# A LayerNorm that centres onto token partitions: squares summed and rows scaled on ScalarE, turned back on TensorE, with a new order of all operations

**Trace summary.** How to read it: one execution, slowest core, us unless ns; L and a number is a source line. 1 busy time by engine, 2 the same in 40 slices (tenths; PEclk the granted TensorE clock), 3 DMA queues, 4 the chain that set the end, 5 groups by cost and what they waited for, 6 DMA issues and landing times.

```text
span 452.1 us, 6513 instructions
## 1 busy us (share of the span) xinstructions
PE 340.4 (75%) x2400; PEld 221.6 (49%) x2400; DVE 292.6 (65%) x626; ACT 217.3 (48%) x473; POOL 150.4 (33%) x102
## 2 busy tenths in 40 slices
PE   1557578889788988898899889979978866574235
PEld 0532243655565665566465655646554544563013
DVE  5017337158668968986887779887896566536421
ACT  1221055475555567547754865675476563123010
POOL 6110100110645072516234550714355060406220
PEclk9965569599989999999999999899999995678555
DMA  8423112010610331050105111500400400040000
GB/s 247 179 70 93 27 35 60 1 36 12 151 27 13 76 91 36 1 128 15 36 14 117 29 32 27 126 4 1 116 3 1 108 9 1 1 106 22 12 1 12
DMA packets 23696, 23.46 MB, mean 52 GB/s; under 512 B 3568, under 2 KB 21360, under 8 KB 23536
## 3 DMA queue, kind: packets, MB, share of 16 engines
q1 hardware_dynamic: 23520, 19.57, 17.5%
q10 hardware_dynamic: 144, 3.47, 1.9%
HBM read 14.51 MB, written 2.10 MB: 37 GB/s over the span
## 4 chain that ended last, share of the span: by engine, by line
PE 47%; DVE 24%; issue 15%; ACT 7%; POOL 6%; POOLq 0%; ACTq 0%; DVEq 0%
DVE mixed L895 4%; DVE top L830 4%; PE o_bank L378 4%; PE r_one L371 4%; PE h_sum L463 3%; PE r_two L371 3%; DVE mixed L904 3%; PE r_two L518 2%; PE a_even L430 2%; PE a_odd L407 2%; PE o_bank L567 2%; PE h_even L451 2%; PE a_odd L430 2%; PE h_sum L504 2%; DVE st L926 2%
## 5 line engine op out<-in xcount | busy, mean ns | idle before, releaser
L791 POOL TENSOR_TENSOR hrs<-hvar,mhalf 128x32 f32<-128x32 f32 x8 | 44.0, 5494 | 39.7 <-DVE hvar L949 39.7
L830 DVE TENSOR_REDUCE top<-a_even 128x2 f32<-128x512 f32 x64 | 44.1, 689 | 14.2 <-PE a_odd L430 7.4
L644 ACT ACTIVATE probs<-h_even 128x512 f32<-128x512 f32 x64 | 38.2, 596 | 24.7 <-PE h_odd L451 21.3
L830 DVE TENSOR_REDUCE top<-a_odd 128x2 f32<-128x512 f32 x64 | 43.8, 684 | 1.8 <-PE a_even L430 1.4
L926 DVE TENSOR_TENSOR_SCAN st<-dec_rep,v_rep 128x1024 f32<-128x1024 f32 x16 | 38.1, 2379 | 5.5 <-POOL v_rep L783 4.4
L644 ACT ACTIVATE probs<-h_odd 128x512 f32<-128x512 f32 x64 | 38.2, 597 | 5.8 <-PE h_odd L451 4.5
L784 POOL TENSOR_TENSOR v_rep<-v_rep,rk 128x1016 f32<-128x1016 f32 x16 | 37.4, 2338 | 0.0
L463 PE MATMUL h_sum<-probs,v_pad 128*32 128x256 f32 x512 | 34.1, 385 | 0.0
L430 PE MATMUL a_even<-k_stack,q_stack 62*128 62x256 bf16 x128 | 26.6, 291 | 4.0 <-DVE top L830 3.2
L430 PE MATMUL a_odd<-k_stack,q_stack 62*128 62x256 bf16 x128 | 26.7, 292 | 3.2 <-DVE top L830 3.0
L451 PE MATMUL h_even<-q_stack,k_stack 64*128 64x256 bf16 x128 | 25.0, 276 | 4.9 <-ACT probs L644 4.9
(11 more groups left out here) (160 smaller groups left out, 794.3 us busy)
## 6 DMA issues: line engine op xcount, KB each, us to landing
v_rep<-values SPq DMA_DIRECT2D x16, 511.5 KB, 5.4
W<-in_weights ACTq DMA_DIRECT2D x1, 3392.0 KB, 11.2
q_stack<-parts SPq DMA_DIRECT2D x48, 64.0 KB, 2.0
k_stack<-parts SPq DMA_DIRECT2D x48, 64.0 KB, 2.0
xin<-in_x SPq DMA_DIRECT2D x8, 128.0 KB, 3.0
xin<-in_ctx SPq DMA_DIRECT2D x8, 128.0 KB, 3.0
values<-vt SPq DMA_DIRECT2D x8, 128.0 KB, 1.8
out<-yo SPq DMA_DIRECT2D x8, 128.0 KB, 4.6
```

The source lines that it names most:

```text
L644: act.activation(flat(probs[turn % PROBS][:, :, :]), h_score[HEAD_ORDER[turn] % 2][:, :], ACT.Exp, scale=SCORE_SCALE).then_inc(s_probs, 1)
L791: pool.tensor_tensor(hrs[:, :], hvar[:, :], mhalf[:, :], ALU.pow).then_inc(s_hrs, 1)
L830: dve.tensor_reduce(top[:, :, H0 // 2 * (head % 2) + head // 2], a_score[head % 2][:, :].rearrange("p (a t) -> p a t", a=2), AX.X, ALU.max ...
```

**Timings so far.**

- median of 3 runs: 456.57 us (454.81 to 457.0)
- the profiled execution: 453.9 us, of which the span of the trace is 452.1 us
- PE busy: 340.4 us, 75%
- DVE busy: 292.6 us, 65%
- ACT busy: 217.3 us, 48%
- POOL busy: 150.4 us, 33%
- mean granted TensorE clock: 0.869

**Task.**

```python
def layer_norm(x, g, b):                      # over the 128 channels
    mu = jnp.mean(x, axis=-1, keepdims=True)
    var = jnp.mean(jnp.square(x - mu), axis=-1, keepdims=True)
    return (x - mu) * jax.lax.rsqrt(var + EPS) * g + b
...
q = layer_norm(q, ln_q_g, ln_q_b)             # x plus positions
kv = layer_norm(kv, ln_kv_g, ln_kv_b)         # context plus positions
Q = split(q @ Wq); K = split(kv @ Wk); V = split(kv @ Wv)
attn = jnp.einsum('bhqd,bhkd->bhqk', Q, K) / math.sqrt(DH)
ctx = jnp.einsum('bhqk,bhkd->bhqd', jax.nn.softmax(attn, axis=-1), V)
r = ctx @ Wo + q
h = layer_norm(r, ffn_ln_g, ffn_ln_b)
out = jax.nn.gelu(h @ W1 + b1, approximate=False) @ W2 + b2 + r
```

**Patch.** The centring matmul has its operands swapped: the 128 tokens are the stationary operand and the (symmetric) centring matrix moves, so the result has tokens on partitions and channels on the free axis. ACT squares with `accum_out`, which gives each token's sum of squares; DVE turns it into variance plus EPS in one instruction from SBUF; POOL's power is as before; ACT scales each row by `rstd` read from a [128, 1] column; PE transposes the rows back, and `affine` and `fn` read the transposed result from PSUM. `var`, `spread`, `nrm` (DVE), `h_var`, `h_spread` and `nrm_h` (DVE) are gone, and so are the ACT copies of the deviations. `BEGIN` and `AT` have new numbers throughout.

```diff
-                    pe.matmul(a_even[:, :], w("center"), flat(zsum[:, :, :]), start=True, stop=True).then_inc(s_centred, 1)
-                if a := due(at, "PE", "var"):
-                    pe.wait_ge(s_dev, a.n * 2 + 2)
                     for j in range(4):
-                        mm = pe.matmul(a_odd[:, j:j + 1], devsq[:, j // 2, (j % 2) * 128:(j % 2) * 128 + 128], w("mean"),
-                                       start=True, stop=True)
-                    mm.then_inc(s_var, 1)
-                if a := due(at, "PE", "spread"):
...
+                        mm = pe.matmul(a_even[:, j * 128:(j + 1) * 128], flat(zsum[:, :, :])[:, j * 128:(j + 1) * 128], w("center"), start=True, stop=True)
+                    mm.then_inc(s_centred, 1)
+                if a := due(at, "PE", "turn_nrm"):
+                    pe.wait_ge(s_nrm, a.n + 1)
                     for j in range(4):
-                        mm = pe.matmul(a_odd[:, j * 128:(j + 1) * 128], rstd_a[:, j:j + 1].broadcast_to([128, 128]), ident,
-                                       start=True, stop=True)
-                    mm.then_inc(s_spread, 1)
+                        mm = pe.transpose(a_odd[:, j * 128:(j + 1) * 128], nrm[:, j, :], ident)
+                    mm.then_inc(s_nrm_T, 1)
...
                 if a := due(at, "ACT", "dev"):
                     act.wait_ge(s_centred, a.n + 1)
-                    act.activation(flat(devsq[:, :, :]), a_even[:, :], ACT.Square).then_inc(s_dev, 1)
-                    act.activation(flat(dev[:, :, :]), a_even[:, :], ACT.Copy).then_inc(s_dev, 1)
+                    if a.n >= 1:
+                        act.wait_ge(s_vareps, a.n)
+                    for j in range(4):
+                        ins = act.activation(devsq[:, j, :], a_even[:, j * 128:(j + 1) * 128], ACT.Square, accum_out=squares[:, j:j + 1])
+                    ins.then_inc(s_dev, 1)
+                if a := due(at, "ACT", "nrm"):
+                    act.wait_ge(s_rstd, a.n + 1)
+                    for j in range(4):
+                        ins = act.activation(nrm[:, j, :], a_even[:, j * 128:(j + 1) * 128], ACT.Copy, scale=rstd_a[:, j:j + 1])
+                    ins.then_inc(s_nrm, 1)
                 if a := due(at, "ACT", "affine"):
-                    act.wait_ge(s_nrm, a.n + 1)
+                    act.wait_ge(s_nrm_T, a.n + 1)
...
-                    act.activation(qn[a.ring][:, :], nrm[:, 0, :], ACT.Identity, scale=v("ln_q_g"), bias=v("ln_q_b")).then_inc(s_qkvn, 1)
+                    act.activation(qn[a.ring][:, :], a_odd[:, 0:T], ACT.Identity, scale=v("ln_q_g"), bias=v("ln_q_b")).then_inc(s_qkvn, 1)
...
                 if a := due(at, "DVE", "var_a"):
-                    dve.wait_ge(s_var, a.n + 1)
-                    dve.tensor_scalar(var_a[:, :], a_odd[:, 0:4], EPS, None, ALU.add).then_inc(s_vareps, 1)
-                if a := due(at, "DVE", "nrm"):
-                    dve.wait_ge(s_spread, a.n + 1)
-                    dve.tensor_tensor(flat(nrm[:, :, :]), a_odd[:, :], flat(dev[:, :, :]), ALU.mult).then_inc(s_nrm, 1)
+                    dve.wait_ge(s_dev, a.n + 1)
+                    dve.tensor_scalar(var_a[:, :], squares[:, :], 1.0 / C, EPS, ALU.mult, ALU.add).then_inc(s_vareps, 1)
```

More of the change, by code:

```diff
@@ L64 @@
     "a": {
[L65 to L69, removed]
+        "SP": {"load": 0, "spill": (2322, 2430, 2430)},
+        "PE": {"centre": 1792, "turn_nrm": 1951, "qk": 2014, "v": 2032},
@@ L70 @@
+        "ACT": {"dev": 1861, "nrm": 1920, "affine": 1985, "high": 2040, "v_pad": 2062, "middle": 2162},
+        "POOL": {"zsum": 1726, "rstd_a": 1996},
+        "DVE": {"var_a": 1808, "left": 2072, "parts": 2352},
     },
     "g": {
-        "SP": {"guard": 385},
-        "PE": {"top": (0, 10, 49, 102, 153, 154, 204, 230, 261, 262, 284, 295, 328, 353, 375, 382), "guard": 428},
-        "DVE": {"top": (53, 59, 119, 128, 157, 166, 206, 227, 247, 256, 283, 317, 341, 342, 360, 379), "guard": 439},
+        "SP": {"guard": 380},
@@ L75 @@
+        "PE": {"top": (0, 7, 47, 131, 134, 191, 191, 253, 265, 276, 314, 326, 353, 372, 389, 410), "guard": 436},
+        "DVE": {"top": (39, 71, 82, 152, 152, 209, 230, 245, 277, 299, 303, 317, 351, 371, 390, 401), "guard": 417},
     },
     "r": {
[L77 removed]
[3 rows of a table removed]
[L81 to L82 removed]
+        "SP": {"values": 170, "v_rep": (174, 179)},
[3 rows of a table added]
@@ L83 @@
+        "DVE": {"norm1": 0, "xh1": 101, "sx1": 152, "mix": (229, 244, 274), "mixed": 286, "ruk": 523, "gate": 392, "scan": (550, 656),
+            "rst_high": 691},
     },
     "o": {
[L85 to L89, removed]
+        "SP": {"store": 1863},
@@ L90 @@
+        "PE": {"bonus": 0, "read": (25, 59), "turn_read": 133, "turn_att": 324, "o_wo": 365, "turn2": 411, "ff_in": 508, "ff_out": 641},
+        "ACT": {"read": 106, "ag": 341, "xt2": 379, "kk": 603},
+        "POOL": {"hrs": 487, "rstd2": 489},
+        "DVE": {"heads": 161, "attn": 297, "agg": 334, "x2": 351, "xh2": 377, "xkr": 413, "y": 654, "yo": 657},
     },
     "h": {
-        "PE": {"scores": (0, 7, 108, 108, 114, 163, 189, 215, 233, 254, 305, 306, 334, 344, 363, 385), "sums": (143, 333, 393, 441),
-            "turn_sums": 475, "turn_ctx": 496, "wo": 516, "h_centre": 547, "h_var": 604, "h_spread": 662, "ffn1": 696, "ffn2": 729},
@@ L94 @@
[L94 to L97, removed]
+        "PE": {"scores": (0, 48, 50, 77, 99, 104, 166, 201, 210, 263, 277, 306, 310, 312, 332, 362), "sums": (135, 308, 318, 402), "turn_sums": 415,
+            "turn_ctx": 446, "wo": 462, "h_centre": 498, "h_turn": 538, "ffn1": 626, "ffn2": 718},
@@ L98 @@
+        "ACT": {"probs": (6, 68, 79, 117, 149, 155, 160, 164, 166, 241, 245, 250, 252, 285, 306, 370), "sums": 385, "ctxn": 485, "h_dev": 573,
+            "nrm_h": 621, "fn": 627, "to_gelu": 589, "gelu": 657, "to_exp": 727},
+        "POOL": {"rstd_h": 636},
+        "DVE": {"ctxq": 411, "res": 456, "var_h": 530, "x1": 700},
     },
```

64 lines of the change are left out of this document (32 added, 32 removed), and 16 rows, old and new, of tables (AT, BEGIN).

**After the run.** Faster: a run takes 3.1% less time than it did.

The changed kernel takes 442.0 us (median of 4 runs, 440.58 to 442.87), the kernel before 456.42 beside it: ratio 0.969, 95% interval 0.965 to 0.972. On another chip the same pair gave 443.2 and 456.5, ratio 0.967 (0.960 to 0.974). The forecast was 454.4, with a range of 439 to 467: the time lies in the range, but the gain is 3.1% where 0.5% was forecast.

A forecast was written before the change was run, and what follows sets the result against it. Neither PE, nearest to full, nor DVE, close behind, was taken as the bound alone. Start -5 and -1.7, middle +0.7, +5.7 and +0.8, end -1.5 and -1.2 gave -2.2 us: 456.6 to 454.4 us, range 439 to 467.

The forecast's parts named there:

- rival A: Middle: PE is the bound and gives its saving back, 1.0 to 2.1 us for each of seven batches; 441 us, chance 0.22.
- The start: Stages a around the first h: shorter norm chain, -5 us for three in series, -1.7 for the fourth.
- The accumulator: ACT's squares: the sum output was priced at 0.1 us per block, within 0 to 0.2.
- The walk: Middle: one batch followed, `rk` to next `rk` 44.2 us, +1.9; +5.7 for three batches, +0.7 and +0.8 for others.
- PE's saving: PE in a middle batch: 2.1 us less busy time, spent as 3.5 us of wait at `h_turn` and `ffn1`.
- the last h: End: `ruk` no longer meets `rst_low` and `x1` comes sooner, partly taken back by `rst_high`; -1.5 us.
- the last r: End: the `ruk` collision goes and `scan1` meets `rst_low` instead; -1.2 us, nothing changes after.
- B: Slower by turn-taking of POOL and DVE, decided by `yo` over 1.5 us in most batches, `x1` late; 465 us, chance 0.27.
- C: ACT's squares: accumulator costs 0.2 us or more for each of 6 per batch, on the chain; 460 us, chance 0.08.
- D: PE's clock: longer waits bring more time at 1.2 GHz, about 1 us lost per batch; 461 us, chance 0.06.
- the signs for the forecast: Profile after: `h_turn` waits 2 us, `ffn1` 1, `rst_low` over 4 or `yo` over 1.5, `rk` to `rk` 43 to 45.

The follow-up runs named there:

- Experiment 1: The changed kernel's new norm operations put at the places of the old ones they replace, other places as in the kernel before: 463.8 us, ratio 1.014.
- experiment 11: Kernel before, old norm kept, with the seventh batch's `ruk` moved behind the last `nrm_h` and the last `sx1` ahead of the seventh `heads`: 454.8 us, ratio 0.994.
- experiment 7: Changed kernel with only the first half of the contraction in `vg` and `rk`, so less PE work per batch: 438.0 us, ratio 0.955.

**Where the prediction held and where it failed.**

The time, 442.0, lies in the stated 439 to 467, and that is luck: the lower bound was opened by rival A, whose mechanism did not happen, and the forecast's own sum is off by 7.8 us in the middle and 4.4 in the seventh period and the end, both the same way.

*The start, right in its way and near in its size.* -6.7 was forecast (-5 for three stages, -1.7 for the fourth); the first `rk` copy is 6.0 us earlier, 4.3 to 9.3 over the pairs of profiles. For batch 2 the step was -2.05 to -2.5 and is -2.4. Experiment 1 adds a limit: with the norm at the old places the first `rk` is 2.2 to 3.9 later than with the new ones, so part of the gain needs the places too.

*The accumulator, right.* Its price was put at 0.1 of 0 to 0.2 us per block. The changed kernel's ACT timeline shows it as an instruction of its own:

```profile
157.49 0.26 ACT L655 ACTIVATE devsq_h<-h_odd 128x128 f32<-128x128 f32 x1
157.65 0.19 ACT L655 ACTIVATION_READ_ACCUMULATOR devsq_h<-h_odd 128x1 f32 x1
157.74 0.27 ACT L655 ACTIVATE devsq_h<-h_odd 128x128 f32<-128x128 f32 x1
```

Squares start 0.25 us apart, of which 0.16 to the read: 0.09 a block for it. Four scaled copies take 1.14 (forecast 1.15), two 0.61 (0.63).

*The middle, the step that failed.* The walk gave +7.2 us over the middle batches (0.7 + 5.7 + 0.8); it is -0.6 (-0.5 in the second pair of profiles). For the three batches with all stages, a5 to a7 beside h2 to h4, it gave +5.7; their periods change by -1.2, +1.0 and -0.4. The walk's kind of wait is there: `h_turn` waits in all eight batches, 18.1 us in all, 2.3 on average as forecast; `yo` is held off by `rst_low` (1.72, 0.55 and 2.08 us in the three batches with all stages); POOL's `rst_low` takes up to 4.25. But the walk's times are too late. Measured from the start of `rk` against the walk, in the first of these batches (`rk` at 150.51, a5) and in the third (234.58, a7):

| | walk | a5 | a7 |
|---|---|---|---|
| first scan | 11.7 | 9.3 | 10.8 |
| `h_turn` | 11.5 | 10.7 | 10.7 |
| `x1` | 18.8 | 16.2 | 17.6 |
| `vg` | 36 to 37 | 34.5 | 33.6 |
| next `rk` | 44.2 | 41.1 | 40.5 |

Two errors are in it. The first is an order taken from one batch. I read ACT's order off the places of h4 and a7, `h_dev`, `to_gelu`, `a.dev`, `nrm_h`, and took it for all. BEGIN shifts the stages against each other: for a4, a5 and a6 `a.dev` stands right beside `h_dev`, ahead of the table load, and `var_a` ahead of `var_h` on DVE. So in a5 `var_a` is free 2.2 us sooner than walked, and with it both scans, `rst_low`, `yo` and `x1`: of the 3.1 us too many, 2.6 are there by `x1`.

The second error is in the batch that the walk was made for. In a7 the order is the walked one, and its mechanism is there: ACT's squares of a end at 244.7, `var_a` and the scans follow, and the chain runs through them:

```profile
242.20 1.28 ACT L669
243.70 1.04 ACT devsq L603 x8
245.11 0.34 DVE ruk L912
...
250.18 2.09 DVE yo L988
```

Against the same batch of the kernel before, the first scan is 2.7 later (walk 3.6), and yet `x1` is 0.4 earlier (walk 0.9 later), `vg` 0.6 later (walk 2 to 3) and the period 0.4 shorter (40.9 to 40.5; walk 1.9 longer). That this batch took 40.9 before and not the 42.35 walked from is 1.4 of the 3.7 us too many; of the rest some 1.3 are there by `x1` and 1.0 come behind it. Which instructions the walk got wrong there the runs do not show.

*PE's saving.* 2.1 us a batch was the size, taken near its lower bound; the windows show 1.3 over the six batches of the middle, and 1.4 over its second to fourth, which have all stages. The sentence that it "is not missing: it is spent as wait at `h_turn` and `ffn1`" is what the waits show: from 150 to 320 us these two are 7.6 + 2.7 us in four batches, 2.6 a batch (3.5 forecast), and neither is among PE's waits there before but for 0.7 at `h_spread`. A third wait, 3.7 us for `th` ahead of `maa2`, is new as well and was in no term.

*The end, two terms mis-sized.* For the last h -1.5 was forecast, and the seventh period is 7.1 us shorter (5.1 with the second profile). `rk` copy to `x1` fell by 3.9: the `ruk` meeting that the forecast named is a cause, since `nrm_h` and the second scan stood behind it, but experiment 11 gives it and the place of `sx1` about 3 us together, and what `rk` copy to `x1` owes to the norm is not separated. `sx1` ahead of `heads` was noted for the middle and left out of the end, where `x1` to `maa1` fell by 2.2. For the last r -1.2 was forecast, and from the eighth `rk` copy on it is 0.0: `ruk`'s meeting of 2.67 us is gone, and in its place `yo` takes 1.27 and the second scan 4.42 us beside POOL.

*The rivals.* A's 441 is the time measured, but not by A's way: PE's saving did not shorten the middle. B's condition (`yo` over 1.5 in most batches) was met in three of eight, four in the second profile, and `x1` was not late. C wanted squares over 0.3 us apart; they are 0.25. D: the clock over the middle is 0.98 and 0.96, against 0.99 and 0.97 before, so neither the waits nor the six transposes brought it below the 0.95 named as the sign. Of the signs for the forecast, the waits at `h_turn` and `ffn1` and `rst_low` over 4 us came; `rk` to `rk` of 43 to 45 us did not (41.2, 42.9 and 40.5 in the full batches).

**What to carry to other kernels.**

When two engines are each about 80% busy or more under an order written by hand (PE 84% and DVE 79% in this middle), busy time taken off one of them is no gain by itself: experiment 1 lost, experiment 7 got back a third of what it took away, and the change's own middle gave nothing, while 1.2 to 1.3 us added to PE or DVE cost 1.3 to 2.0 each time. Judge a place by what stands in the time that it covers: `ruk`'s 0.6 us between `var_h` and the scan, and the table load ahead of `nrm_h`, were worth 11 to 15 us each. A walk must be made for each alignment of the stages that occurs, with the order of every engine written out for that batch, and against that same batch of the kernel before.

**What the runs showed of the hardware.**

A sum output of ACT's activation is a separate instruction of 0.19 to 0.23 us, half hidden by the next.

Of a DVE instruction with two SBUF inputs and one of POOL, the one that starts second is held: `rstd_h` 0.73 or 2.61, `xkr` 0.35 or 2.53, `yo` 0.42 or up to 2.08, POOL's `rst_low` 2.35 or up to 4.25 beside a second scan. DVE instructions that read PSUM were not: the 80 instructions of the mixes (`mixed`, L896) in the changed kernel, most of them with POOL busy, took 0.34 to 0.35 each, and `y` 0.40 to 0.42 with POOL busy in six of eight.

PE's clock fell to half at 403 us in the changed kernel and stayed there to the end, 438. With fillers it stayed at half until about 434 us, from 404 in the one run and from 417 in the other, though PE had hardly an idle moment from 418 on in both.
